# Expert blocks in two lists, the first routed inside the last attention step

### What is the reference?

```python
x = x + layernorm(attention(layernorm(x)))        # 16 heads, random features, (4, 1024, 128)
h_in = layernorm(x)                               # 4096 tokens
logits = h_in @ gate_w.T + gate_b                 # 8 experts
probs = softmax(logits); top 2 of 8 give gate weights, zero elsewhere
h = relu(einsum('nd,edh->neh', h_in, w1) + b1)    # hidden 512
y = einsum('neh,eho->neo', h, w2) + b2
x = x + layernorm(einsum('ne,neo->no', gates, y))
```

### Which lines change?

The 71 blocks are split into two lists. The first has 24 blocks, all full, filled with tokens of sequences 0 and 1 only; it is routed on VectorE and TensorE inside the last step of the attention, and its blocks are gathered from then on. The second has 47 blocks and takes the rest of the tokens, among them those of sequences 0 and 1 that found no place in a full block; it is routed between the blocks of the first list. The end of the attention of sequence 3 also runs between blocks of the first list. Each one-hot row is one instruction of its own with the index factor folded in, so that ScalarE and GpSimd no longer take part in it. The bias `b1` is added by ScalarE in the relu (four instructions with a bias column each, instead of one), `b2` by VectorE in the copy out of the accumulators. ScalarE copies `w1` of the block, which VectorE did. All block loops are unrolled; indices are read where they lie instead of being copied to a fixed place; up to 16 gathers may be ahead instead of 8. `xn_rows` and `y_rows` are laid out so that one partition's tokens lie side by side.

```diff
 HC = HID // P
 N = NC * L
 TT = N // P
-NB = (2 * N + NX * (P - 1)) // P
+NB = 71
+NBA = 24
+NBB = NB - NBA
...
 HB = 4
 HOT = 4
+HOT_A = 2 * TA // HOT
...
-        xg, xgT = carve(UN, E), carve(2, E)
+        xg = rope_sb[:, :, :].rearrange("p a f -> p (a f)").rearrange("p (n e) -> p n e", e=E)
+        xgT = carve(2, E)
...
+            def gather(n):
+                k = n % XR
+                if n >= XR:
+                    pool.wait_ge(S.xg_done, n - XR + 1)
+                pool.indirect_dma_start(
+                    out=xg[:, k, :], out_offset=None, in_=xn_d[0:N // 2, :] if n < NBA else xn_d,
+                    in_offset=bass.IndirectOffsetOnAxis(ap=idx[:, 0, n:n + 1], axis=0)).then_inc(s[f"g_land{k}"], 16)
+            def scatter(n):
+                k = n % UN
+                pool.wait_ge(S.y_ready, n + 1)
+                pool.indirect_dma_start(
+                    out=y_d, out_offset=bass.IndirectOffsetOnAxis(ap=idx[:, 1, n:n + 1], axis=0),
+                    in_=y_sb[:, k, :], in_offset=None).then_inc(s[f"s_land{k}"], 16)
+            last = NC - 1
+            pool.wait_ge(S.rot_ready, 4 * NC)
+            pool.wait_ge(S.xn_st0, 16 * NC // 2)
+            pool.wait_ge(S.xn_st1, 16 * NC // 2)
+            pool.wait_ge(S.idx_ready, 1)
+            for n in range(6):
+                gather(n)
+            power(zvp, zr, 0, S.z_var, 2 * NC - 1, S.z_rstd)
+            gather(6)
+            power(zvp, zr, 1, S.z_var, 2 * NC, S.z_rstd)
+            gather(7)
+            add_x(last, 0)
+            gather(8)
+            add_x(last, 1)
+            power(yvp, yr, 0, S.y_var, 2 * NC - 1, S.y_rstd)
+            gather(9)
+            power(yvp, yr, 1, S.y_var, 2 * NC, S.y_rstd)
+            for n in range(10, XR):
+                gather(n)
+            for n in range(NBA - XR):
+                scatter(n)
+                gather(XR + n)
+            for n in range(NBA - XR, NBA - 2):
+                scatter(n)
+            pool.wait_ge(S.xn_st0, 16 * NC)
+            pool.wait_ge(S.xn_st1, 16 * NC)
+            pool.wait_ge(S.idx_ready, 2)
+            ahead = NBA
+            for n in range(NBA - 2, NB):
+                while ahead < min(NB, 2 * (n - NBA + 3) + NBA, n + XR - 1):
+                    gather(ahead)
+                    ahead += 1
+                scatter(n)
...
+            def block_step(n):
+                if n < NB:
+                    here = expert(n, n)
+                    if n >= 2:
+                        act.wait_ge(S.h_done, n - 1)
+                    act.activation(w1c[:, n % 2, :], w1_sb[:, bass.ds(here, 1), :].rearrange("p o f -> p (o f)"),
+                                   ACT.Copy).then_inc(S.w1_ready, 1)
+                if n >= 1:
                     act.wait_ge(S.h_done, n)
-                    act.activation(hid[:, (i - 1) % 2, :], H_BANK[(i - 1) % 2][:, :], ACT.Relu)\
-                        .then_inc(S.hid_ready, 1)
-                if isinstance(n, int) and n == 5:
+                    for c in range(HC):
+                        ins = act.activation(
+                            hid[:, (n - 1) % 2, P * c:P * c + P], H_BANK[(n - 1) % 2][:, P * c:P * c + P], ACT.Relu,
+                            bias=b1T[:, :].rearrange("p (x c) -> p x c", c=HC)[:, bass.ds(before[0], 1), c])
+                    ins.then_inc(S.hid_ready, 1)
+                if n < NB:
+                    before[0] = here
+            before, expert = [None], experts_of(act)
+            copy(T_BANK[:, :], attT[:, 1, :], S.at_done, 2 * NC, S.at_copied)
+            act.wait_ge(S.ld_w, 32)
+            for n in range(NB + 1):
+                block_step(n)
...
+            def rank(h, ranks, totals):
+                pe.wait_ge(S.masks, h + 1)
+                pe.wait_ge(S.route_const, 1)
+                cols = TA * NX * (h + 1)
+                pe.matmul(ranks, tri16[:, :], mask16[:, 0:cols], start=True, stop=True)
...
+            def place_a(m):
+                pe.wait_ge(S.hot_ready, m + 1)
+                for i in range(HOT):
+                    k = (HOT * m + i) // TA
+                    ins = pe.matmul(IDX_A[:, NBA * k:NBA * k + NBA], hot_r[:, m % HB, i, :], hot_b[:, m % HB, i, 0:NBA],
+                                    start=(m + i == 0), stop=False, skip_group_check=True)
+                ins.then_inc(S.hot_used, 1)
...
+                        if not nxt and j == 4:
+                            rank(0, RANK_A, TOTAL_A)
...
                     outputs(c, 1)
+                    if not nxt:
+                        place_a(0)
+                        place_a(1)
...
+            def output(n, e, between):
+                pe.wait_ge(S.hid_ready, n + 1)
+                if n + 2 < NB and n + 2 != NBA:
+                    pe.wait_ge(S.xg_copied, n + 3)
+                elif n >= 2:
+                    pe.wait_ge(S.y_ready, n - 1)
+                for c in range(HC):
+                    ins = pe.matmul(XY_BANK[n % 2][:, E:2 * E], hid[:, n % 2, P * c:P * c + P],
+                                    w2_sb[:, bass.ds(e, 1), c, :].rearrange("p o f -> p (o f)"),
+                                    start=(c == 0), stop=(c == HC - 1), skip_group_check=True)
+                    if c == 0:
+                        between()
+                ins.then_inc(S.y_done, 1)
...
-                pe.matmul(H_BANK[q][:, :], b1_all[:, :],
-                          sel1[:, bass.ds(e, 1), :, :].rearrange("p o c t -> p (o c t)"),
-                          start=True, stop=False, skip_group_check=True)
...
-                pe.matmul(dst[:, 0:E], sel2[:, bass.ds(e, 1), :].rearrange("p o t -> p (o t)"), b2_all[:, :],
-                          start=False, stop=True, skip_group_check=True).then_inc(S.y_done, 1)
...
+            for n in range(1, NBA):
+                block_step(n)
+                if n == 5:
+                    x2_transposes(last, 0)
+                if n == 6:
+                    pe.wait_ge(S.z_read, 2 * NC - 1)
+                    logits(last, 0)
+                    x2_transposes(last, 1)
+                if n == 8:
+                    logits(last, 1)
+                if n == 12:
+                    rank(1, RANK_B, TOTAL_B)
+                if n >= 17:
+                    place_b(2 * (n - 17))
+                    place_b(2 * (n - 17) + 1)
+            block_step(NBA)
+            place_b(14)
+            place_b(15)
+            gather_transpose(NBA)
+            for n in range(NBA + 1, NB + 2):
...
+            def second_choice(half):
+                link(dve.scalar_tensor_tensor(out=half.prob2, in0=half.one1, scalar=-FAR,
+                                              in1=half.lg.rearrange("p t e -> p (t e)"), op0=ALU.mult, op1=ALU.add))
+                choose(half, tokens(half.prob2), half.one2, 1)
+                dve.tensor_tensor(mask16[:, half.cols], half.one1, half.one2, ALU.add).then_inc(S.masks, 1)
...
+            def hot_a(m):
+                if m >= HB:
+                    dve.wait_ge(S.hot_used, m - HB + 1)
+                for i in range(HOT):
+                    k, t = divmod(HOT * m + i, TA)
+                    dve.tensor_scalar(hot_r[:, m % HB, i, :], iota_r[:, :], row[:, k, t:t + 1], None, ALU.is_equal)
+                    ins = dve.tensor_scalar(hot_b[:, m % HB, i, 0:NBA], iota_b[:, 0:NBA], blk[:, k, t:t + 1],
+                                            place_of[:, t:t + 1], ALU.is_equal, ALU.mult)
+                ins.then_inc(S.hot_ready, 1)
...
+            def hot_b_group(m):
+                dve.wait_ge(S.hot_used, HOT_A + m - HB + 1)
+                for i in range(HOT):
+                    k, t = divmod(HOT * m + i, TT)
+                    at = t % TA
+                    dve.tensor_scalar(hot_r[:, m % HB, i, :], iota_r[:, :], row[:, k, t:t + 1], None, ALU.is_equal)
+                    ins = dve.tensor_scalar(hot_b[:, m % HB, i, :], iota_b[:, :], blk[:, k, t:t + 1],
+                                            place_of[:, at:at + 1], ALU.is_equal, ALU.mult)
+                ins.then_inc(S.hot_ready, 1)
...
+            def indices_a():
+                dve.wait_ge(S.hot_used, HOT_A)
+                got, v, far = ix[:, 0:2, 0:NBA], ix[:, 2, 0:NBA], ix[:, 3, 0:NBA]
+                link(dve.tensor_copy(got, IDX_A[:, 0:2 * NBA].rearrange("p (k b) -> p k b", k=2)))
+                dve.tensor_scalar(far, ix[:, 1, 0:NBA], 0.0, float(N), ALU.is_gt, ALU.mult)
...
+            def blocks(n):
+                q = n % 2
+                if n < NB:
+                    dve.wait_ge(S.xg_done, n + 1)
+                    dve.tensor_copy(xgT[:, q, :], XY_BANK[q][:, 0:E]).then_inc(S.xg_copied, 1)
+                if n >= 2:
+                    e = expert(n - 2, n)
+                    k = (n - 2) % UN
+                    if n >= UN + 2:
+                        dve.wait_ge(s[f"s_land{k}"], 16 * ((n - 2) // UN))
+                    dve.wait_ge(S.y_done, n - 1)
+                    dve.tensor_tensor(y_sb[:, k, :], XY_BANK[q][:, E:2 * E],
```

(255 more changed lines are left out.)

403 lines of the change are left out of this document (162 added, 241 removed).

### Where does the old version spend its time?

The page is one execution under the profiler, slowest core; times in us unless marked ns, Lnnn a source line. Parts: engine busy times, 40 slices in busy tenths (PEclk is TensorE's granted clock), DMA queues, the critical chain, the costliest instruction groups (busy, mean ns, idle before and its releaser), DMA issues.

```text
span 459.5 us, 9429 instructions
## 1 busy us (share of the span) xinstructions
PE 330.5 (72%) x2705; PEld 297.5 (65%) x2706; DVE 285.5 (62%) x1075; ACT 183.5 (40%) x337; POOL 286.1 (62%) x344
## 2 busy tenths in 40 slices
PE   1759999999999954014349999999889998884000
PEld 1659798899899853002239998888788887773000
DVE  4674489899896579989854744344443444430792
ACT  1477696778778411003202222222222222221693
POOL 4384365565564129605474777877778777785385
PEclk9959999999999995555559999999999999999555
DMA  6890000100000101000011111111111111221773
GB/s 130 251 276 1 1 1 2 35 12 0 23 23 4 45 1 47 0 0 1 0 41 30 52 50 51 51 51 47 50 51 51 51 51 48 52 52 54 226 219 92
DMA packets 27340, 25.57 MB, mean 56 GB/s; under 512 B 3968, under 2 KB 21968, under 8 KB 27312
## 3 DMA queue, kind: packets, MB, share of 16 engines
q1 hardware_dynamic: 22768, 15.91, 12.3%
q0 software_dynamic: 4544, 9.32, 7.4%
HBM read 16.36 MB, written 8.85 MB: 55 GB/s over the span
## 4 chain that ended last, share of the span: by engine, by line
PE 26%; POOL 23%; DVE 23%; issue 16%; DMA 4%; ACT 3%; SPq 1%; POOLq 1%; DVEq 1%; ACTq 0%
POOL y_rows L466 10%; POOL qphi L460 9%; PE bank L724 4%; PE bank L931 4%; PE bank L943 3%; PE bank L685 3%; DVE xn L1013 2%; PE bank L750 2%; DVE zst L997 2%; DMA qphi<-xn_rows,gat_i 2%; DVE w_sb L1394 2%; POOL rot L363 2%; DVE rot L1291 1%; PE bank L703 1%; PE bank L672 1%
## 5 line engine op out<-in xcount | busy, mean ns | idle before, releaser
L630 ACT ACTIVATE qphi<-bank 128x512 f32<-128x512 f32 x71 | 42.4, 597 | 147.1 <-PE bank L931 147.1
L466 POOL DMA_INDIRECT y_rows<-qphi,sca_i x71 | 70.9, 999 | 21.3 <-issue 19.8
L460 POOL DMA_INDIRECT qphi<-xn_rows,gat_i x71 | 69.9, 984 | 17.0 <-issue 12.1
L931 PEld LDWEIGHTS bank<-qphi,w1c 128*128 128x128 f32 x568 | 76.6, 196 | 2.5
L931 PE MATMUL bank<-qphi,w1c 128*128 128x128 f32 x568 | 76.6, 279 | 0.0
L943 PE MATMUL bank<-w_sb,qphi 128*128 x568 | 75.7, 277 | 0.0
L943 PEld LDWEIGHTS bank<-w_sb,qphi 128*128 128x128 f32 x568 | 69.8, 194 | 0.1
L1338 DVE COPY sca_i<-idx 128x1 uint32 (+1 forms) x71 | 10.9, 154 | 89.9 <-PE bank L948 89.9
L750 PE MATMUL bank<-s_sb,qphi 128*128 128x144 f32 x256 | 34.2, 290 | 1.0 <-DVE att L1066 0.4
L351 POOL TENSOR_TENSOR rot<-rope_sb 128x256 f32<-128x256 f32 x32 | 22.9, 742 | 18.7 <-DVE rope_sb L1034 18.7
L919 PE MATMUL bank<-ident,qphi 128*128 128x128 f32 x71 | 21.6, 304 | 17.6 <-DMA qphi<-xn_rows,gat_i 10.5
(11 more groups left out here) (178 smaller groups left out, 711.3 us busy)
## 6 DMA issues: line engine op xcount, KB each, us to landing
w_sb<-in_w SPq DMA_DIRECT2D x1, 2048.0 KB, 9.6
xn_rows<-xn SPq DMA_DIRECT2D x8, 256.0 KB, 2.3
kphi<-y_rows SPq DMA_DIRECT2D x8, 256.0 KB, 3.3
w_sb<-y_rows SPq DMA_DIRECT2D x8, 256.0 KB, 4.1
out<-w_sb SPq DMA_DIRECT2D x8, 256.0 KB, 2.3
qphi<-xn_rows,gat_i POOLq DMA_INDIRECT x71, 2.6
y_rows<-qphi,sca_i POOLq DMA_INDIRECT x71, 2.3
x_sb<-in_x SPq DMA_DIRECT2D x1, 512.0 KB, 3.9
```

Source lines behind the costliest of these rows:

```text
L460: pool.indirect_dma_start(out=xg[:, i + j, :], out_offset=None, in_=xn_d, in_offset=bass.IndirectOffsetOnAxis(ap=gat_i[:, i + j:i + j + 1] ...
L466: pool.indirect_dma_start(out=y_d, out_offset=bass.IndirectOffsetOnAxis(ap=sca_i[:, k:k + 1], axis=0), in_=y_sb[:, k, :], in_offset=None). ...
L630: act.activation(hid[:, (i - 1) % 2, :], H_BANK[(i - 1) % 2][:, :], ACT.Relu)\
L931: ins = pe.matmul(dst, w1c[:, q, P * c:P * c + P], xgT[:, q, :], start=False, stop=True, skip_group_check=True)
```

### What were the times without the change?

| | |
|---|---|
| time, median of 3 runs | 474.45 us |
| the three runs | 461.65, 475.13, 474.45 us |
| profiled execution, span | 459.5 us |
| TensorE matmuls busy | 330.5 us (72%) |
| VectorE busy | 285.5 us (62%) |
| GpSimd busy | 286.1 us (62%) |
| ScalarE busy | 183.5 us (40%) |

### What did the forecast say?

GpSimd's transfers were taken to bound the blocks: first gather 183 + 186 to last scatter + 7 layer-norm + 10 idle = 386 us, 34 earlier. Profile 459.5 becomes about 425; against the 474.45 median, 434 us, range 415 to 454.

### What happened to the run time?

Slower: a run takes 3.2% more time than it did.

The changed kernel is slower: 476.18 and 476.43 us against 461.65 and 461.79 us, a ratio of 1.0315 with a 95% interval of 1.0285 to 1.0345. The first gather starts at 194.37 us in the changed kernel's and at 182.40 us in that of the kernel with banks of its own, which is the same up to that point; hence the last column.

A forecast was written before the change was run, and what follows sets the result against it.

The forecast's parts named there:

- the blocks hang on GpSimd's transfers: Expert blocks: GpSimd's 142 gathers and scatters set the pace, 140.8 us plus 38.3 us of gaps; bias matmuls off TensorE gain nothing.
- the first gather moves to 183 us: Start of the blocks: routing the first list inside the last attention step brings the first gather from about 233 to 183 us.
- The two terms named: Last attention step on VectorE: about 10 us of small routing operations and 10 us for eight one-hot groups.
- GpSimd takes over 7 us of layer-norm work: Between GpSimd's transfer issues: layer-norm work moved to it adds 7 us.
- VectorE has some 75 us of work in the first list where GpSimd has 66: First list: second routing, sixteen one-hot groups, 24 blocks and late attention fill VectorE some 75 us; GpSimd has 66.
- GpSimd idles 10 us at the change of lists: Between first and second list: GpSimd waits for VectorE, counted as 10 us idle.
- forecast for 386 us: End of the blocks: the last scatter comes at 386 us, 34 us earlier, with the combining tail unchanged.
- The strongest way to lose: Routing beside GpSimd's work: 192 one-hot rows and serial routing take twice their time, about 487 us; slower overall given 0.04.
- the prediction's 23 us for sixteen groups: Second list's routing on VectorE: sixteen wider one-hot groups were put at 23 us.
- the 50 us that it names: In the losing case, the change from first to second list comes 50 us later.

### Why was the prediction wrong?

The main cause. The changed kernel took 476.3 us where 434 was forecast, and lost 14.6 us to the kernel before, because TensorE and VectorE took turns while the second list was routed between the first list's last blocks: 66.1 us in which VectorE was busy for 38.2, TensorE for 39.1 and GpSimd for 10.6. TensorE's output matmul of a block waited for VectorE's copy of the input two blocks later, since both share an accumulator bank; that copy stood behind 2.9 us of one-hot instructions in VectorE's order; and VectorE then waited for that matmul. With other banks for the outputs, which takes that wait away, and nothing else changed, the kernel took 445.4 us instead of 476.3, and 462.9 us was the kernel before beside it. With the banks as they were and only the copy moved ahead of the one-hot rows it took 454.7 us.

- **That the blocks hang on GpSimd's transfers, so that bias matmuls taken from TensorE buy nothing by themselves: nearly right.** The second list needs 130.2 us for 47 blocks, filling and draining included, and GpSimd is busy for 92.9 of them with 0.3 us of issue beside each of 95 transfers. But the two are close: in the changed kernel the chain of waits that ended last runs through TensorE there, and with separate banks GpSimd has the largest share of it and the second list is 5.7 us shorter. The bias part alone was not run.
- **That the first gather moves to 183 us: right.** It started at 182.4 us in the profile with separate banks, which change nothing up to there. The two terms named, 10 us of small routing operations and 10 us of one-hot rows inside the last attention step, came to some 11 and 12 us on VectorE's timeline; the prediction shows no sum that leads from them to 183, so only the instant is confirmed.
- **That GpSimd takes over 7 us of layer-norm work: about right.** Six such operations are on its timeline between the gathers, at 1.04 to 1.28 us each, 6.75 us in all.
- **That VectorE has some 75 us of work in the first list where GpSimd has 66, so that GpSimd idles 10 us at the change of lists: wrong, and this is the step that failed.** The work was overestimated: VectorE was busy for 61 us (22.6 + 38.2) between the first gather and the second list. But the time was 121 us. The sum set one engine's busy time against another's, as if both ran without a pause from the first gather on. GpSimd's idle time was 56.5 us instead of 10, and those 46.5 us are nearly the whole miss: the last scatter, forecast for 386 us, came at 434 (445.7 less 12.0). The alternation is the larger part of them: with separate banks the idle time was 31.7 us (TensorE's clock, higher there, has a share in that). The other 22 us or so remain there, since the second list's routing stands behind block 13 in VectorE's order and comes when GpSimd has most of the first list's transfers behind it; no run moved that routing forward, so this part is read from the trace and not shown by a change.
- **The strongest way to lose named in the prediction was not the one.** It was one-hot instructions stretched to twice their time beside GpSimd. They took 1.45 us a group of four rows, just what the prediction's 23 us for sixteen groups gives; in one step looked at, only the one beside a scatter's issue took 0.42 us instead of 0.29. (The 487 us given for this case is 3 us more than the forecast 434 and the 50 us that it names.)
- **What the diff showed and was passed over.** The line that makes the output matmul wait for the copy of the input two blocks on is in the diff, and so is the order of VectorE's list, a block and then two one-hot groups. Put side by side they show before any run that rows, copy, TensorE's answer and addition follow one another. How long they take is read from the changed kernel's trace: 2.9 us for the rows, 0.3 for the copy, 2.0 of waiting for TensorE and 0.3 for the addition, near the 5.4 us of a step in which the output matmuls ran at the higher clock; the mean step is 6.0.

The Trainium skill says the two facts behind this. "PSUM — Partial Sum Buffer", in the section "PSUM bank collisions raise a hardware error", has it that two engines may not touch one bank on the same partitions at once, not even in different columns, and that different banks run clean; so a wait between copy and matmul was needed as long as they shared a bank, and the run with separate banks shows that the sharing, in this order of VectorE's, cost the 31 us. The same page, in "Engine vs sequencer instructions", calls VectorE's queue strictly first in, first out; the trace agrees, in that the copy at 282.25 us starts right behind the last one-hot instruction, which started at 282.05 us, although TensorE's transpose of its input had ended near 279.3 us.

### What carries over to other kernels?

Work interleaved into an engine's order is hidden only if no other engine's next step waits for something that stands behind it in that order: for each piece, ask which semaphore the other engine needs next, and put its producer ahead of the piece (22 us here), or take the dependence away (31 us). Ask as well when the piece starts: work that an engine's order holds back until its partner is nearly through finds little left to hide behind (31.7 us of GpSimd's waiting remained here without the alternation). When, as in the stretch here, every engine is busy for less than 60%, look for two engines that name each other as releaser, not for the busiest one. The busy time of one engine is a lower bound for a stretch; add each answer of the other engine that the order forces it to await.

### What was not expected of the hardware?

- TensorE's granted clock followed the waiting. In the stretch of alternation it was 0.67, with eight output matmuls taking 1.15 us in one step and up to 2.07 us in others; when the wait was removed it was 0.99 with no other help. Here the waiting between engines was thus paid for twice, though the second payment was the smaller (an estimate of 0.6 us of a 6.0 us step). Six filler matmuls a step brought it to 0.81 only.
- An indirect transfer's issue on GpSimd was nearly the same in both kernels: 0.98 to 1.00 us on the mean and mostly a gap of 0.30 us, before as after, in loops and unrolled, with indices copied to a fixed place or read where they lay.
- A one-hot instruction of 47 float16 columns took VectorE 0.31 us on the mean and one of 24 columns 0.29 us; one of 128 columns, which does one operation instead of two, took 0.25 us. They overlap and follow one another after 0.18 us on the mean, so at these widths their number counted and not their columns.
